# Graph attention: the running maximum reads the counts, other units go through PSUM, the first group's maximum moves into the update

**Trace summary.** The page is one execution under the profiler, slowest core; times in us unless marked ns, Lnnn a source line. Parts: engine busy times, 40 slices in busy tenths (PEclk is TensorE's granted clock), DMA queues, the critical chain, the costliest instruction groups (busy, mean ns, idle before and its releaser), DMA issues. The chain is left out here.

```text
span 2462.2 us, 36746 instructions
## 1 busy us (share of the span) xinstructions
PE 2051.5 (83%) x9303; PEld 1146.0 (47%) x9304; DVE 1577.9 (64%) x3858; ACT 1209.9 (49%) x1924; POOL 821.4 (33%) x851
## 2 busy tenths in 40 slices
PE   2777779989999999299999999996872787787787
PEld 1333335545555555177777677775551222222223
DVE  5999922321211123377777777776368999999996
ACT  1489802212212222255545454543455777787786
POOL 2777700002202112377777777775000000000000
PEclk9999779989999999599999999998985998898897
DMA  3500010000000010133333333334000000000000
GB/s 128 157 1 1 1 28 2 5 2 1 5 2 1 6 19 18 51 100 105 101 102 102 100 102 104 99 103 83 2 5 1 1 1 9 9 1 9 9 1 20
DMA packets 130493, 98.42 MB, mean 40 GB/s; under 512 B 77115, under 2 KB 115598, under 8 KB 130098
## 3 DMA queue, kind: packets, MB, share of 16 engines
q0 software_dynamic: 22848, 70.61, 10.3%
q1 hardware_dynamic: 103942, 22.74, 5.1%
q10 hardware_dynamic: 3564, 3.40, 0.4%
HBM read 89.41 MB, written 20.03 MB: 44 GB/s over the span
## 5 line engine op out<-in xcount | busy, mean ns | idle before, releaser
L975 PE MATMUL cv_py<-counts,part 125*128 125x500 fp8e4 (+1 forms) x2800 | 540.6, 356 | 12.8 <-DVE counts L1183 12.1
L1335 POOL DMA_INDIRECT gm_hs<-table,gm_slot x416 | 459.3, 1104 | 182.7 <-issue 100.8
L1880 PE MATMUL at_pn<-at_w,heads 125*65 125x500 f32 (+1 forms) x700 | 355.0, 620 | 95.8 <-DVE at_w L2121 95.5
L975 PEld LDWEIGHTS cv_py<-counts,part 125*128 125x128 f16 x2800 | 258.4, 98 | 290.2 <-DVE part L1220 12.5
L1367 PE MATMUL gm_pg<-gm_W,gm_hid 128*128 128x256 f32 x1664 | 389.2, 387 | 0.0
L1367 PEld LDWEIGHTS gm_pg<-gm_W,gm_hid 128*128 128x128 f32 x1664 | 309.6, 191 | 82.4 <-issue 44.6
L1400 ACT ACTIVATE gm_high<-gm_gate 128x1024 f16<-128x1024 f32 x104 | 109.9, 1057 | 275.8 <-DVE gm_gate L1435 275.8
L1082 POOL TENSOR_TENSOR cv_work<-cv_work,row_gamma 125x1024 f32<-125x1024 f32 (+1 forms) x21 | 44.4, 2114 | 598.8 <-ACT cv_work L1118 598.8
L770 PE MATMUL cs_acc<-cs_oh_k,cs_oh_s 128*125 128x500 bf16 x547 | 171.2, 434 | 72.6 <-DVE cs_oh_k L723 37.0
L2121 DVE SCALAR_TENSOR_TENSOR at_w<-at_e,counts 125x500 f32<-125x500 f32 (+1 forms) x350 | 211.9, 623 | 10.2 <-ACT at_e L1986 8.2
L2077 DVE SCALAR_TENSOR_TENSOR at_best<-at_masks,logit,at_best 125x500 f32<-125x500 f32 (+1 forms) x336 | 212.5, 679 | 0.8 <-ACT at_masks L1956 0.8
(11 more groups left out here) (315 smaller groups left out, 2957.6 us busy)
## 6 DMA issues: line engine op xcount, KB each, us to landing
gm_attr_t<-attr_t SPq DMA_DIRECT2D x416, 32.0 KB
attr_t<-in_edge_attr_t POOLq DMA_DIRECT2D x1, 12500.0 KB, 44.5
edge_all<-pairs SPq DMA_DIRECT2D x416, 1.0 KB, 1.6
gm_hs<-table,gm_slot POOLq DMA_INDIRECT x416
X<-in_x ACTq DMA_DIRECT2D x5, 625.0 KB
table<-X SPq DMA_DIRECT2D x6, 500.0 KB
out<-at_y POOLq DMA_DIRECT2D x6, 500.0 KB, 8.2
pairs<-nat SPq DMA_DIRECT2D x1, 768.0 KB
```

The lines of the kernel that those rows point to most:

```text
L975: m = nc.tensor.matmul(py[:, g % 2, h, 0:k * P], part[:, i, h * 128:(h + 1) * 128], C[:, i, s0 * P:(s0 + k) * P], start=first and n == 0, ...
L1335: p.indirect_dma_start(out=hs[:, q, j, :], out_offset=None, in_=dram["table"], in_offset=bass.IndirectOffsetOnAxis(ap=slot[:, q, j:j + 1], ...
L1880: nc.tensor.matmul(pn[:, n % 2, 0:k * P], H[:, i, n % 2, :], w[:, u % WB, 0:k * P], start=first, stop=last).then_inc(used, 1)
```

**Timings so far.**

| what | value |
|---|---|
| time, median of 3 | 2459.8 us (2459.53 to 2461.39) |
| the profiled execution: its time, its span | 2463.99 us, 2462.2 us |
| PE busy, share of the span | 2051.5 us, 83% |
| DVE (VectorE) busy | 1577.9 us, 64% |
| ACT (ScalarE) busy | 1209.9 us, 49% |
| POOL (GpSimd) busy | 821.4 us, 33% |
| mean granted TensorE clock | 0.922 |

**Computes.**

```python
# L2, node update
upd = silu(concatenate([h, aggr], -1) @ U1 + c1) @ U2 + c2
x = layernorm(x + (h + upd))
# L3, attention: 3125 nodes, 50000 edges, 2 heads of 64
h  = (feat @ W).reshape(N, H, D)
el = sum(h * attn_l[None], -1);  er = sum(h * attn_r[None], -1)
e  = leaky_relu(el[src] + er[dst], 0.2)
m  = segment_max(e, dst)
ee = exp(e - m[dst])
alpha = ee / segment_sum(ee, dst)[dst]
out = segment_sum(alpha[:, :, None] * h[src], dst)
out = relu(relu(out + gat_bias) @ lin_W + lin_b)
```

**Change tried.** The mask is dropped. A bound on |el| is worked out in the update from W3 and attn_l (column sums of squares, a square root), and each el is mapped to a level between 0.5 and 15.5, which is inside the range of the counts' own scale (C1 = 16). The running maximum is then of min(count, level), read from the fp8 counts. The level is mapped back when the maximum is used. Two of three units go through PSUM in place of one of two. The first group's maximum is taken block by block in the update, as its logits come.

```diff
+REACH, MID = C1 / 2 - 0.5, C1 / 2
+SLACK = 2e-6
 def update_nodes(nc, ctx, dram, tab):
...
+                    if s == 0:
+                        pe.wait_ge(squared, 1)
+                        for i in range(2):
+                            m = nc.tensor.matmul(po[:, 0, 0:2], ones[:], wa_dot[:, i, :], start=i == 0, stop=i == 1)
+                        m.then_inc(summed_w, 1)
...
+                    if s == 0:
+                        a.wait_ge(summed_w, 1)
+                        a.activation(bound[:, 0, :], po[:, 0, 0:2], ACT.Sqrt, bias=tiny[:], scale=D * 1.01).then_inc(bounded, 1)
...
+                def take_best(i):
+                    k = GROUPS[0][1]
+                    for h in range(2):
+                        b = best[:, h, 0:k * P]
+                        t = C[:, i, 0:k * P]
+                        if i == 0:
+                            ins = v.tensor_scalar(b, t, level[:, i, h:h + 1], None, ALU.min)
+                        else:
+                            v.wait_ge(bestd, 2 * (i - 1) + h + 1)
+                            ins = v.scalar_tensor_tensor(b, t, level[:, i, h:h + 1], b, ALU.min, ALU.max)
+                        ins.then_inc(bestd, 1)
...
                 for s in range(NG + 2):
                     if s < NG:
                         hidden(s)
+                    for i in blocks_at(s - 1):
+                        v.wait_ge(leveled, s - 2)
+                        take_best(i)
                     if 0 <= s - 1 < NG:
                         normalize(s - 1)
                     if s >= 2:
                         logits_of(s - 2)
+                for i in blocks_at(NG + 1):
+                    v.wait_ge(leveled, NG)
+                    take_best(i)
...
         def in_psum(u):
-            return u % 2 == 1
+            return u % 3 != 0
...
-                def mask(g, i):
-                    s0, k = GROUPS[g]
-                    u = NB * g + i
-                    need(a, bestd, 2 * (u - EB + 1))
-                    a.activation(masks[:, u % EB, 0:k * P], C[:, i, s0 * P:(s0 + k) * P], ACT.Identity, bias=minus_half[:], scale=BIG).then_inc(masked, 1)
...
-                for i in range(NB):
-                    mask(0, i)
                 row(0)
                 a.wait_ge(chain, 2)
                 high(1)
+                high(2)
...
-                        t = masks[:, u % EB, 0:k * P]
+                        t = C[:, i, s0 * P:(s0 + k) * P]
...
-                for i in range(NB):
-                    take_best(0, i)
                 take_top(0)
-                for u in range(0, AHEAD, 2):
+                for u in range(0, AHEAD, 3):
                     leak(u)
```

More of the change, by code:

```diff
@@ L1504, in update_nodes @@
         xt = sb("xt", [128, 2, MOV * P])
+        C, logit, best, level, bound = (tab[n] for n in ("counts", "logit", "best", "level", "bound"))
+        a128 = sb("a128", [128, 128])
+        wa, wa_dot = sb("wa", [128, 2, 128]), sb("wa_dot", [128, 2, 2])
+        ones, tiny = sb("ones", [128, P]), sb("tiny", [P, 1])
+        per = sb("per", [P, 2])
         prod = sb("prod", [P, 2, MOV, 128])
@@ L1509, in update_nodes, with blocks_at @@
         names = ("loaded", "const", "turned", "cat", "first", "sig", "hid", "second", "chain", "stats",
-                 "root", "normed", "xturned", "xt", "heads", "heads_out", "taken")
+                 "root", "normed", "xturned", "xt", "heads", "heads_out", "taken", "best", "squared", "normed_w", "bound", "level")
         loaded, const, turned, catd, first, sig, hidd, second, ch, stats, root, normed, xturned, xtd, heads, \
-            heads_out, taken = map(sem, names)
+            heads_out, taken, bestd, squared, summed_w, bounded, leveled = map(sem, names)
+        def blocks_at(s):
+            if s < 2:
+                return []
+            s0, k = GROUPS[s - 2]
+            return list(range(s0, s0 + k))
         with nc.Block() as block:
@@ L1522, in _ @@
                                  .partition_broadcast(P)).then_inc(loaded, 16)
+                sp.dma_start(a128[:], dram["L3_gnn_attn_l"].rearrange("h d -> (h d)")
+                             .partition_broadcast(128)).then_inc(loaded, 16)
                 with nc.allow_non_contiguous_dma(reason="256 numbers, once"):
@@ L1532, in _ @@
                 p.memset(tab["heads"][:], 1.0).then_inc(const, 1)
-                p.wait_ge(const, 3)
+                p.memset(ones[:], 1.0).then_inc(const, 1)
+                p.memset(tiny[:], 1e-30).then_inc(const, 1)
+                p.wait_ge(const, 5)
                 p.affine_select(out=eye[:], in_=eye[:], compare_op=ALU.not_equal, fill=1.0, base=0,
@@ L1538, in _ @@
             def _(pe):
-                pe.wait_ge(loaded, 16 * 8)
-                pe.wait_ge(const, 4)
+                pe.wait_ge(loaded, 16 * 9)
+                pe.wait_ge(const, 6)
                 def turn(g):
@@ L1567, in second_product @@
                     need(pe, taken, g)
+                    pe.wait_ge(bounded, 1)
                     for j in range(k):
@@ L1611, in _ @@
             def _(a):
-                a.wait_ge(loaded, 16 * 8)
-                a.wait_ge(const, 4)
+                a.wait_ge(loaded, 16 * 9)
+                a.wait_ge(const, 6)
                 def take(g):
@@ L1644, in _ @@
                                    "a").then_inc(normed, 1)
+                    if s == 0:
+                        a.wait_ge(summed_w, 1)
+                        a.activation(bound[:, 0, :], po[:, 0, 0:2], ACT.Sqrt, bias=tiny[:], scale=D * 1.01).then_inc(bounded, 1)
             @block.vector
             def _(v):
-                v.wait_ge(loaded, 16 * 8)
-                v.wait_ge(const, 4)
+                v.wait_ge(loaded, 16 * 9)
+                v.wait_ge(const, 6)
                 n = [0]
+                def take_best(i):
[9 more added lines that the diff above has]
+                        ins.then_inc(bestd, 1)
                 def link(ins):
@@ L1689, in logits_of @@
                                              op=ALU.add, axis=AX.X))
+                    for h in range(2):
+                        m = v.tensor_scalar(level[:, s0:s0 + k, h], logit[:, 0, s0:s0 + k, h], per[:, h:h + 1], MID,
+                                            ALU.mult, ALU.add)
+                    m.then_inc(leveled, 1)
+                link(v.tensor_tensor(wa[:], W3[:], a128[:].rearrange("p (a d) -> p a d", a=1)
+                                     .broadcast_to((128, 2, 128)), ALU.mult))
+                link(v.tensor_reduce(wa_dot[:], wa[:].rearrange("p i (h d) -> p i h d", h=2), op=ALU.add, axis=AX.X))
+                v.tensor_tensor(wa_dot[:], wa_dot[:], wa_dot[:], ALU.mult).then_inc(squared, 1)
                 for s in range(NG + 2):
@@ L1692, in _ @@
                         hidden(s)
+                    if s == 0:
+                        v.wait_ge(bounded, 1)
+                        link(v.reciprocal(per[:], bound[:, 0, :]))
+                        link(v.tensor_scalar(per[:], per[:], REACH, None, ALU.mult))
+                    for i in blocks_at(s - 1):
+                        v.wait_ge(leveled, s - 2)
+                        take_best(i)
                     if 0 <= s - 1 < NG:
@@ L1696, in _ @@
                         logits_of(s - 2)
-BIG = 1e30
+                for i in blocks_at(NG + 1):
+                    v.wait_ge(leveled, NG)
+                    take_best(i)
 LEAK = 0.2
@@ L1721, in attention @@
         eps = sb("eps", [P, 1])
-        minus_half = sb("minus_half", [P, 1])
         el_low = sb("el_low", [P, NB, 2])
@@ L1727, in attention @@
         LW = sb("LW", [128, D])
-        masks = sb("masks", [P, EB, MOV * P])
-        best = sb("best", [P, 2, MOV * P])
+        best, level, bound = tab["best"], tab["level"], tab["bound"]
+        er_off = sb("er_off", [P, NB, 2])
         top = sb("top", [P, MOV, 2])
@@ L1761, in attention @@
         loaded, const, chain = sem("loaded"), sem("const"), sem("chain")
-        masked, bestd, best_turned, rd, rowed, row_out = map(sem, (
-            "masked", "best", "best_turned", "r", "rowed", "row_out"))
+        bestd, best_turned, rd, rowed, row_out = map(sem, (
+            "best", "best_turned", "r", "rowed", "row_out"))
         leaked, high_done, added, exps, weighed, used = map(sem, ("leaky", "high", "added", "exps", "weighed", "used"))
@@ L1769, in attention, with in_sbuf_until, in_psum_until, best_at @@
             "beyond_in", "x_leaky", "x_exps", "x_weighed", "x_used"))
-        NCONST = 7
+        NCONST = 6
         UNITS = 2 * NB * NG
         def in_psum(u):
-            return u % 2 == 1
-        def mask_at(s):
+            return u % 3 != 0
+        def in_sbuf_until(u):
+            return (u + 2) // 3
+        def in_psum_until(u):
+            return u - in_sbuf_until(u)
+        def best_at(s):
             return [i for i in range(NB) if i * 5 // 3 == s]
@@ L1809, in _ @@
                 p.memset(eps[:], 1e-5).then_inc(const, 1)
```

(64 more changed lines are left out.)

**After the run.** Run time went down by 1.1%.

The changed kernel took 2433.4 us (2428.4 to 2436.9, 4 runs) against 2460.6 us before: ratio 0.9885, 95% interval 0.9865 to 0.9906. It is about 27 us faster, and half of the 52.5 us that were forecast did not come. 2433.4 lies above the forecast's range, 2388 to 2428.

The account below looks back on a forecast made before the run. VectorE was taken to bound the kernel from about 1893 us to the end. Leaky sums 38, less 3 for stalls, plus 32.5 for the first maximum, less 15 given back: 52.5 us saved, 2407 us, 8 in 10 between 2388 and 2428.

Parts of the forecast that it names:

- the two places of gain: In attention, fewer leaky sums on VectorE, about 38 us; at its head, the first group's maximum moved into the update, 32.5 us.
- 33 less 3: Five full groups: 33 us gained from fewer leaky sums; 3 us allowed in all for TensorE's additions stalling VectorE.
- The three terms for leaky sums: Gains from leaky sums falling to one unit in three: five groups 33 us, the sixth about 4, the small one 2.
- the small one 2: Short last group: fewer leaky sums on VectorE gain 2 us.
- 8.3 operations of 793 ns, 6.6 us: Each full group of 50 units: VectorE loses 8.3 leaky sums of 793 ns, gaining 6.6 us.
- the sixth (TensorE nearly as full) about 4: Sixth group: fewer leaky sums gain about 4 us, as TensorE is nearly as full as VectorE.
- 15 us given back: Update: the first group's maximum, 32.5 us off attention's head, returns as 50 operations of about 650 ns, costing 15 us.
- Reading counts instead of masks costs nothing: Running maximum: reading counts in place of masks is free, since the weighting reads them at 679 ns already.
- The way to a slower kernel: TensorE at half clock for two or three groups, about 118 us each, update giving back 32.5: near 2490 us; slower 0.04.

**Why the prediction was wrong in size.**

The direction was right, and the two places of gain as well. The prediction said 2407 us, from 2388 to 2428; measured were 2433.4. The main cause of the measured outcome: VectorE, which bounds attention in the full groups, lost its leaky sums there (21.7 us in five full groups), and the first group's maximum moved from a place where TensorE stood idle to one where part of it is hidden (13.5 us). Reading the counts directly gave 3 us at most. The same split of units that wins the 21.7 us costs 0.9 us in the sixth group and 11.4 in the short one. About 2 us are left, ahead of the first maximum, where one of the two traces that are compared has 3.4 us at half clock. With the old split in the short group alone the kernel took 2416.8 us, inside the forecast's range; by its stretch from the update to the end, which is 9.4 us shorter than the change's, it would be 2424 us, inside it as well.

Against the terms of the forecast, the short group is 13 us short (a gain of 2 forecast, a loss of 11.4 measured), the five full groups 8 (33 less 3 against 21.7), the sixth 5 (4 against -0.9) and the first maximum 4 (17.5 against 13.5); the 3 us of the direct reading and the 2 ahead of the first maximum go the other way. The three terms for leaky sums make 39 (33, 4 and 2); the forecast put them at about 38.

Point by point, as the prediction put them:

- "the small one 2" (a gain of 2 us in the short group from fewer leaky sums). This is the step that failed. From the short group's maximum to the end the kernel took 67.1 us, before 56.7. The forecast priced the 125-column group as a small copy of the 500-column ones, bounded by VectorE, and held that VectorE bounds the kernel to its end. The trace of the kernel before has it otherwise (busy time of PE, PEld, DVE, ACT and POOL in the last 62 us, then the granted clock):

```profile
2400.00:2462.00 62.00, 44.48 (x184) 24.59 (x184) 41.60 (x139) 41.82 (x113) 4.18 (x5) 0.79 0.07 20
```

  VectorE is busy 41.60 of 62 us there, no more than ScalarE (41.82) and less than TensorE (44.48). After the change it was busy 3.24 of 6 us in a window of the short group, ScalarE 5.45 and TensorE 5.25. With two of three units through PSUM the exponential waits for TensorE's addition, and TensorE's clock falls to 1.2 GHz 16 us behind the group's maximum; with one of two it held until 28 to 30 us behind it. In the two windows behind the fall TensorE is full, 6.00 of 6.00 us, and does 24 and 22 matmul records in 6 us, where with the old split it did 35 and 36. Putting the old split back in that group alone brought the stretch from its maximum to the end to 56.9 us.
- "8.3 operations of 793 ns, 6.6 us" per full group. The mechanism was right, the size too large: measured, against the same kernel with the old split everywhere, were 4.0, 4.8, 4.7, 3.4 and 4.9 us, 21.7 in place of 33 less 3. The mean of one instruction is not its price. VectorE's timeline of the kernel before, with one operation of GpSimd (POOL):

```profile
2100.96 0.68 DVE L2121 SCALAR_TENSOR_TENSOR at_w<-at_e,counts 125x500 f32<-125x500 f32 x1
2101.55 0.73 DVE L2111 SCALAR_TENSOR_TENSOR at_leaky<-at_rows,at_el_rest 125x500 f32<-125x500 f32 x1
2102.20 0.67 DVE L2121 SCALAR_TENSOR_TENSOR at_w<-at_e,counts 125x500 f32<-125x500 f32 x1
...
2104.54 1.32 POOL L1824 TENSOR_TENSOR at_apart<-at_rows 125x500 f32<-125x500 f32 x1 [38.04 <-ACT at_rows L1965]
2104.68 1.72 DVE L2111 SCALAR_TENSOR_TENSOR at_leaky<-at_rows,at_el_rest 125x500 f32<-125x500 f32 x1
```

  A leaky sum is recorded with 0.73 us, but the next instruction starts 0.65 us behind it. Some take 1.72 to 1.82 us, which lifts the mean to 0.793. Each of these runs beside a subtraction of GpSimd, as here at 2104.54: both kernels have twelve such subtractions of 125x500, and beside every one of them one VectorE operation that takes 1.33 to 1.82 us, whichever stands there. The change leaves the subtractions, so it leaves the long operations too. 8.3 times 0.65 is 5.4 us, nearer to what was measured. The Trainium skill (Perfetto Trace Analysis, Optimizing Scalar/DVE Operations) says that part of a profiled latency overlaps with the next instruction; the trace agrees, 0.73 us recorded against 0.65 from start to start.
- "the sixth (TensorE nearly as full) about 4". It lost 0.9 us against the old split. In the middle of that group TensorE was busy 20.00 of 20.00 us at full clock, VectorE 19.86. That TensorE's added additions are the limit there fits this, but was not tested. The parenthesis had named the reason and given it too little weight.
- "15 us given back" by the update, of 32.5. Given back were 18.7 us of 31.7. With the early maximum the update took 121.1 us from its first hidden product, without it 102.5 (another pair of kernels, 122.8 and 104.2, gives the same difference), and before the change 102.2, so that the levels cost next to nothing. The maxima of the last four groups of blocks, not three, come late: they start at 1828 us and behind, take 17.2 us, and from 1820 to 1840 us TensorE is busy only 10.08 of 20 us. The whole move is worth 13.5 us by the stretches (measured twice, with the old split and with the new one), not 17.5.
- "Reading counts instead of masks costs nothing". Right: 48 operations took 31.28 us from f32 masks and 31.28 us from fp8 counts, and the direct reading alone gave a ratio of 0.9989, interval 0.9975 to 1.0004. That ScalarE was freed of 175 masks brought no more than 3 us; it was busy 78.07 of 100 us in a full group, VectorE 98.60.
- The way to a slower kernel, TensorE at its half clock in some full groups, did not come in those groups, where the granted clock of 20 us windows stayed between 0.74 and 1.00. It came in the short group, 11 to 14 us sooner than with the old split, and the forecast did not look there.

What stays open is why the clock falls there. With 400 columns of zeros added behind the products of the short group TensorE had no recorded idle time in the window of the fall, and it fell all the same. How the 10 us divide is read from the trace alone, by the lag of the short group's exponentials behind those of the kernel with the old split in that group. It is 1.6 us just ahead of the fall, 8.3 when the other kernel has lost its clock too, and 10.2 at the end. So some 6.7 us build up while the one kernel runs at half clock (but for 3.4 us) and the other at full. The slower units at full clock have 1.6, and shifting one clamp by a unit, which took away its wait for the exponential ahead of it, brought nothing back (67.2 us from the group's maximum to the end). No run held the clock at full there with the new split, so the price of the half clock is not measured by itself.

**What to carry to other kernels.**

Move work off the bounding engine only where it bounds: a schedule tuned for full tiles is to be looked at again for the short last one, where another engine can set the pace. A split by a rule such as "two of three" is one line to change for the last group, and here that line is worth about 10 us. Price an operation that leaves a full engine by the step from its start to the next start, not by its recorded mean.

**What the runs showed of the hardware that was not expected.**

TensorE's granted clock fell from 1.00 to 0.50 in a window in which it was recorded busy for 6.00 of 6.00 us (with zeros added to the sums of the short group), and stayed at 1.00 in another kernel's window with 5.35 of 6.00 (the old split in that group). The Trainium skill (TensorE: Matmul & The Clock Gate, Part 1) says that the clock has two states, 1.2 and 2.4 GHz, and that recent activity of the array chooses. The trace shows two levels, 0.50 and 1.00; the recorded busy share (matmul ends are modelled in it) did not tell here which it would be.

Beside each of GpSimd's twelve subtractions of 125x500 one VectorE operation took 1.33 to 1.82 us in place of 0.67 to 0.73, in the kernel before and in the changed one.

On ScalarE a clamp that refills the PSUM buffer which the instruction right ahead of it has read starts 0.44 to 0.46 us behind that one; with another instruction between them it starts 0.25 to 0.30 us behind its neighbour.
